# Two narrow attentions: a second, turned score product in place of the transposes of the probabilities

## The diff under test

Each tile is now scored twice. The first product, with queries on the partitions, serves only for the maximum (`maximum`). The maxima of a group of tiles (8 or 16) are transposed together, split into a high and a low half, and moved by SyncE into four spare rows of the queries, where the keys have rows of ones (`turn_shifts`, `place_shifts`). The second product has keys on the partitions, so it subtracts the maximum in the matmul itself and comes out turned (`turned_score`). ScalarE raises it without a bias or an accumulator and copies the high half from the result, one after the other (`exponent`, `high`), and GpSimd takes the low half (`low`). Two products, not three, make the output: the strip of values holds their high half, their low half and a column of ones beside one another, so that the sums of the probabilities come out as a row too. Three heads share a bank of the output; ScalarE saves it, SyncE moves its parts, and GpSimd adds the parts and multiplies by the inverted sums once for a half (`combine`). The hardware loops over the turns are written out. The keys hold the low half in 32 fewer rows, and the spare rows of the queries are filled with zeros by a move. Of the removed code only the constants are shown; the functions that went are above.

```diff
     HEADS, ROWS = shape.heads, shape.heads * W
     OT = H * W // ROWS
     HALF = HEADS * TPB
-    NP = BATCH * HALF
-    SDEEP, PDEEP, HDEEP = 4, 8, 2
-    PB, SB, TB, OB = 0, 1, 5, 7
+    EDEEP, PDEEP, TDEEP = 4, 7, 3
+    PB, SB, TB, OB = 0, 1, 3, 6
+    TRIO, PITCH = 3, 40
     STRIP = P
-    ZEROS = P - W
+    ZEROS = PITCH * (TRIO - 1)
     QUAD = 2 * W
     PAIRS = SLOTS // 2
+    QUERIES = BATCH if shape.keys_each else 2 * BATCH
+    GROUP = 2 * TILES * TPB
+    LEAD, PV = GROUP + 6, 5
+    AHEAD, PLACED, SPLIT = (26, 10, 14) if shape.keys_each else (12, 8, 10)
...
+                def move_queries(u, j):
+                    to = u % QUERIES
                     for pair in range(PAIRS):
+                        base = 2 * QUAD * pair
+                        sp.dma_start(queries_in[0:2 * QUAD, pair, j, to, :].bitcast(F32),
+                                     q[base:base + 2 * QUAD, j, :].bitcast(F32)).then_inc(placed, 16)
+                        for a in range(2):
+                            sp.dma_start(queries_in[2 * QUAD + W * a:2 * QUAD + W * (a + 1), pair, j, to, :].bitcast(F32),
+                                         q[base + QUAD * a:base + QUAD * a + W, j, :].bitcast(F32)).then_inc(placed, 16)
+                    sp.dma_start(queries_in[3 * QUAD:3 * QUAD + 4, :, j, to, :].bitcast(F32),
+                                 core.zeros[:, :, :]).then_inc(placed, 16)
+                def place(u):
...
+                        sp.wait_ge(st_done, HALF * (u - QUERIES + 1))
                     for j in range(STAGED):
+                        sp.wait_ge(ready, projection(u, j) + 1)
                         if is_key(j):
+                            move_keys(u % BATCH, placed)
                         else:
+                            move_queries(u, j)
+                def place_shifts(g):
+                    sp.wait_ge(m_ready, g + 1)
+                    for k in range(GROUP // TPB):
+                        b, s, r, to, _ = place_of(GROUP * g + TPB * k)
+                        for part, m in enumerate((m_hi, m_lo)):
+                            line = 3 * QUAD + 2 * (s % 2) + part
+                            sp.dma_start(queries_in[line:line + 1, s // 2, r, to, :].bitcast(F32),
+                                         m[TPB * k:TPB * (k + 1), g % 2, :].bitcast(F32)).then_inc(m_placed[g % 2], 16)
+                def move_outputs(w):
+                    for h in band_heads(w):
+                        at = PITCH * (h % TRIO)
+                        rows = slice(W * h, W * (h + 1))
+                        sp.dma_start(first[rows], o[at:at + W, w % 2, :]).then_inc(o_moved[w % 2], 16)
+                        sp.dma_start(rest[rows, :], o[at + W:at + 2 * W, w % 2, :]).then_inc(o_moved[w % 2], 16)
+                        sp.dma_start(core.totals[h:h + 1, :], o[at + 2 * W:at + 2 * W + 1, w % 2, :]).then_inc(o_moved[w % 2], 16)
+                def spread_sums(u):
+                    for w in (BANDS * (u + 1) - 2, BANDS * (u + 1) - 1):
+                        sp.wait_ge(o_moved[w % 2], 16 * moves_until(w))
+                    sp.dma_start(sums[:, :], core.totals[0:HEADS, :].unsqueeze(1).to_broadcast([HEADS, W, SEQ])).then_inc(sums_in, 16)
...
+                for s in range(STEPS):
+                    for u in range(1, HALVES):
+                        if s == HALF * u - PLACED:
+                            place(u)
+                    for g in range(ALL_TILES // GROUP):
+                        if s == GROUP * (g + 1) + 3:
+                            place_shifts(g)
+                    for w in range(BANDS * HALVES):
+                        if s == band_last(w) + LEAD + PV + 2:
+                            move_outputs(w)
+                        if s == band_last(w) + LEAD + PV + 3 and w % BANDS == BANDS - 1:
+                            spread_sums(w // BANDS)
...
+                def low(n):
+                    keep = queries_of(tile(n)[2])
+                    pool.wait_ge(pt_hi_ready, n + 1)
+                    G.tensor_tensor(pt_lo[:, n % PDEEP, 0:keep], grown[:, n % EDEEP, 0:keep],
+                                    pt_hi[:, n % PDEEP, 0:keep].bitcast(F32), ALU.subtract).then_inc(pt_ready, 1)
+                def combine(u):
+                    for w in (BANDS * (u + 1) - 2, BANDS * (u + 1) - 1):
+                        pool.wait_ge(o_moved[w % 2], 16 * moves_until(w))
+                    whole = y[:, u // BATCH, u % BATCH * SEQ:(u % BATCH + 1) * SEQ]
+                    G.tensor_tensor(whole, whole, rest[:, :], ALU.add).then_inc(added, 1)
+                    pool.wait_ge(added, u + 1)
+                    pool.wait_ge(inverted, u + 1)
+                    G.tensor_tensor(whole, whole, sums[:, :], ALU.mult).then_inc(combined, 1)
...
             @block.scalar
+                def exponent(n):
+                    keep = queries_of(tile(n)[2])
+                    act.wait_ge(st_done, n + 1)
+                    if n >= EDEEP:
+                        act.wait_ge(pt_ready, n - EDEEP + 1)
+                    nc.scalar.activation(grown[:, n % EDEEP, 0:keep], ps[:, TB + n % TDEEP, 0:keep], ACT.Exp).then_inc(grown_ready, 1)
...
+                    nc.scalar.activation(o[:, w % 2, :], ps[:, OB + w % 2, :], ACT.Identity).then_inc(o_saved, 1)
+                def high(n):
+                    keep = queries_of(tile(n)[2])
+                    if n >= PDEEP:
+                        act.wait_ge(pv_done, n - PDEEP + 1)
+                    act.wait_ge(grown_ready, n + 1)
+                    nc.scalar.activation(pt_hi[:, n % PDEEP, 0:keep], grown[:, n % EDEEP, 0:keep], ACT.Identity).then_inc(pt_hi_ready, 1)
...
+                for s in range(STEPS):
+                    if 0 <= s - LEAD < ALL_TILES:
+                        exponent(s - LEAD)
+                    if 0 <= s - LEAD < ALL_TILES:
+                        high(s - LEAD)
...
             @block.tensor
+                def turn_shifts(g):
+                    pe.wait_ge(shift_ready, GROUP * (g + 1))
+                    bank_free(pe, m_use(g))
+                    T.transpose(ps[0:GROUP, SB + m_use(g) % 2, 0:P], shift[:, g % 2, :], core.ident[:, :]).then_inc(m_turned, 1)
+                def turned_score(n):
+                    b, s, r, to, j = place_of(n)
+                    g = n // GROUP
+                    if n % GROUP == 0:
+                        pe.wait_ge(m_placed[g % 2], 16 * 2 * (GROUP // TPB) * (g // 2 + 1))
+                    if n == 0:
+                        pe.wait_ge(masks_made, 2)
+                    if n >= TDEEP:
+                        pe.wait_ge(grown_ready, n - TDEEP + 1)
+                    keep = queries_of(j)
+                    out = ps[:, TB + n % TDEEP, 0:keep]
+                    T.matmul(out, keys_in[:, s, b * SEQ + j * P:b * SEQ + (j + 1) * P],
+                             queries_in[:, s // 2, r, to, j * P:j * P + keep], start=True, stop=False, skip_group_check=True)
+                    if shape.window and keep > P:
+                        T.matmul(out[:, P:2 * P], core.ident_bf[:, :], window_t[:, :], start=False, stop=False,
+                                 skip_group_check=True)
+                    T.matmul(out[:, 0:P], core.ident_bf[:, :], causal_t[:, :], start=False, stop=True,
+                             skip_group_check=True).then_inc(st_done, 1)
+                def output(n):
+                    u, h, j = tile(n)
+                    b, s, r, to, j = place_of(n)
+                    w = band_of(n)
+                    begins, ends = n == 0 or band_of(n - 1) != w, n == band_last(w)
                     if n % HALF == 0:
+                        pe.wait_ge(strip_ready, u + 1 if shape.keys_each else min(u + 1, BATCH))
+                    if begins and w >= 2:
+                        pe.wait_ge(o_saved, w - 1)
+                    pe.wait_ge(pt_ready, n + 1)
+                    keep = queries_of(j)
+                    at = ((TPB * b + j) * SLOTS + s) * STRIP + ZEROS - (h % TRIO) * PITCH
+                    out = ps[:, OB + w % 2, j * P:j * P + keep]
+                    T.matmul(out, strip_hi[:, at:at + P], pt_hi[:, n % PDEEP, 0:keep], start=begins, stop=False,
+                             skip_group_check=True)
+                    T.matmul(out, strip_lo[:, at:at + P], pt_lo[:, n % PDEEP, 0:keep], start=False, stop=ends,
+                             skip_group_check=True).then_inc(pv_done, 1)
...
+                for s in range(STEPS):
+                    if s < ALL_TILES:
+                        score(s)
+                    for g in range(ALL_TILES // GROUP):
+                        if s == GROUP * (g + 1) + 1:
+                            turn_shifts(g)
+                    if 0 <= s - LEAD < ALL_TILES:
+                        turned_score(s - LEAD)
+                    if 0 <= s - LEAD - PV < ALL_TILES:
+                        output(s - LEAD - PV)
+                    if projected(s):
+                        project_half(*projected(s))
```

(163 more changed lines are left out.)

230 lines of the change are left out of this document (101 added, 129 removed).

## The computation

```python
# layer three: 16 query heads, 4 key heads, a key is seen from its own token up to 128 later
window = (j <= i) & (j >= i - 128)
scores = einsum('bhqd,bhkd->bhqk', q, k) / sqrt(16) + alibi + sliding   # alibi is 0 where j <= i
w = softmax(where(j > i, -inf, scores), axis=-1)
x = x + einsum('bhqk,bhkd->bhqd', w, v).reshape(B, S, 256) @ Wo

# layer seven: 32 score heads (16 of q1, 16 of q2), causal over all 512 tokens
q = concatenate([q1, q2], axis=1); k2 = repeat(k, 2, axis=1); v2 = repeat(v, 2, axis=1)
p = softmax(where(causal, einsum('bhqd,bhkd->bhqk', q, k2) / sqrt(16), min), axis=-1)
y = einsum('bhqk,bhkd->bhqd', p, v2); y1, y2 = y[:, :16], y[:, 16:]
x = x + (y1 - sigmoid(x @ Wlam) * y2).reshape(B, T, 256) @ Wo
```

## The kernel as it stood

| what | value |
|---|---|
| time, median of three runs | 2397.42 us (2395.88 to 2402.93) |
| the profiled execution's own time | 2402.48 us |
| its span in the trace | 2400.7 us |
| mean granted TensorE clock | 0.911 |
| TensorE busy, whole span | 1972.9 us (82%) |
| VectorE, ScalarE, GpSimd busy | 1425.2, 1167.3, 735.7 us |

### Its profile

How to read it: one execution, slowest core, us unless ns; L and a number is a source line. 1 busy time by engine, 2 the same in 40 slices (tenths; PEclk the granted TensorE clock), 3 DMA queues, 4 the chain that set the end, 5 groups by cost and what they waited for, 6 DMA issues and landing times. The chain is left out here.

```text
span 2400.7 us, 40406 instructions
## 1 busy us (share of the span) xinstructions
PE 1972.9 (82%) x12109; PEld 1644.2 (68%) x12109; DVE 1425.2 (59%) x4016; ACT 1167.3 (49%) x3316; POOL 735.7 (31%) x947
## 2 busy tenths in 40 slices
PE   2689998796588689999598599999987668888976
PEld 1568876695477668878498488788775447777763
DVE  6767776313478567776412566666655347777873
ACT  1245554121278235555221577777763237766751
POOL 0344443231155054444132000000012024544531
PEclk9689999798699689999799799999998779999998
DMA  0200000795111200000597100000000111111101
GB/s 25 97 1 1 1 1 3 276 331 178 36 28 27 97 1 1 1 1 1 198 327 242 37 14 13 13 20 28 0 27 0 47 44 36 28 41 39 29 1 42
DMA packets 103196, 140.15 MB, mean 58 GB/s; under 512 B 14022, under 2 KB 65772, under 8 KB 102508
## 3 DMA queue, kind: packets, MB, share of 16 engines
q1 hardware_dynamic: 96428, 123.90, 16.6%
q0 software_dynamic: 4416, 12.06, 1.4%
q10 hardware_dynamic: 2176, 2.10, 0.3%
HBM read 108.93 MB, written 11.27 MB: 50 GB/s over the span
## 5 line engine op out<-in xcount | busy, mean ns | idle before, releaser
L1870 POOL TENSOR_TENSOR prob<-prob,share 128x256 f32<-128x256 f32 (+3 forms) x384 | 253.8, 666 | 284.8 <-DVE share L2005 279.9
L845 POOL TENSOR_TENSOR prob<-prob,share 128x128 f32<-128x128 f32 (+3 forms) x256 | 184.3, 720 | 271.7 <-DVE share L899 270.9
L940 ACT ACTIVATE pt_hi<-ps 128x128 fp32r<-128x128 f32 (+3 forms) x256 | 112.1, 438 | 217.9 <-PE ps L994 217.5
L1917 ACT ACTIVATE prob<-ps,shift 128x256 f32<-128x256 f32 (+3 forms) x384 | 192.0, 500 | 47.1 <-DVE shift L1998 40.6
L2013 DVE TENSOR_TENSOR pt_lo<-ps,pt_hi 128x256 fp32r<-128x256 f32 (+3 forms) x384 | 173.9, 453 | 64.7 <-ACT pt_hi L1928 55.3
L1928 ACT ACTIVATE pt_hi<-ps 128x256 fp32r<-128x256 f32 (+3 forms) x384 | 157.9, 411 | 98.1 <-PE ps L2092 95.4
L892 DVE TENSOR_REDUCE shift<-ps 128x1 f32<-128x128 f32 (+3 forms) x256 | 125.1, 489 | 129.8 <-PE ps L986 123.9
L2092 PE MATMUL ps<-ident,prob 128*128 128x128 f32 x864 | 164.5, 282 | 40.3 <-DVE pt_lo L2013 30.2
L1998 DVE TENSOR_REDUCE shift<-ps 128x1 f32<-128x256 f32 (+3 forms) x384 | 172.4, 449 | 35.0 <-PE ps L2082 34.5
L984 PE MATMUL ps<-kt,qt 128*128 128x128 f32 (+3 forms) x512 | 185.0, 444 | 0.3 <-ACT prob L931 0.2
L1536 PE MATMUL ps<-xt,up 128*128 128x128 f32 x1472 | 175.3, 278 | 0.0
(11 more groups left out here) (451 smaller groups left out, 5516.6 us busy)
## 6 DMA issues: line engine op xcount, KB each, us to landing
up<-in_L_ffn_w SPq DMA_DIRECT2D x92, 512.0 KB, 6.0
dn<-in_L_ffn_w SPq DMA_DIRECT2D x46, 512.0 KB, 5.1
queries_in<-u SPq DMA_DIRECT2D x96, 128.0 KB, 2.3
keys_in<-u SPq DMA_DIRECT2D x80, 64.0 KB, 2.0
wq<-in_L_ffn_wq SPq DMA_DIRECT2D x2, 2048.0 KB
wo<-in_L_ffn_wo SPq DMA_DIRECT2D x2, 2048.0 KB, 15.6
given<-rows SPq DMA_DIRECT2D x4, 1024.0 KB
back<-made SPq DMA_DIRECT2D x8, 256.0 KB, 4.8
```

The source lines that it names most:

```text
L845: nc.gpsimd.tensor_tensor(prob[:, d, 0:keys(n)], prob[:, d, 0:keys(n)], share[:, d, :].to_broadcast([P, keys(n)]), ALU.mult).then_inc(p_no ...
L1870: nc.gpsimd.tensor_tensor(prob[:, d, 0:keys], prob[:, d, 0:keys], share[:, d, :].to_broadcast([P, keys]), ALU.mult).then_inc(p_normed, 1)
L1917: nc.scalar.activation(prob[:, n % PDEEP, 0:keys], ps[:, SB + n % SDEEP, 0:keys], ACT.Exp, bias=shift[:, n % SDEEP, :], accum_out=total[:, ...
```

## Measured

New time over old: 1.1083, so slower.

The changed kernel takes 2659.51 us (median of four runs, 2652.58 to 2665.16) against 2399.19 us for the kernel before on the same chip (2395.88 to 2402.93): ratio 1.1083, 95% interval 1.1049 to 1.1117. It is 260 us slower.

A forecast was written before the change was run, and what follows sets the result against it. SyncE's in-order queue was taken to set the end: wide stage 354 to 415 us, the other 145 to 175, about 90 us more, sum 2487 us. Predicted 2485 us, range 2380 to 2560.

The forecast's parts named there:

- Price and number of the moves: SyncE's queue, narrow attentions: 0.62 us to issue a move; 63 moves, 39 us, in a half of the wide stage.
- Engines alone: Narrow attentions: without the queue the engines would allow about 1.05 us a tile, 270 us for 256 tiles.
- the 51 us of accumulator reads: ScalarE, wide stage: removed reads take 51 us off, saved outputs add 14, so 251 falls to about 214 us.
- Length of a half: About 50 us a half in the wide stage (400 us), 20 to 21 in the other (165 us).
- a loss of 90 us: Both narrow attentions: wide stage 354 to 415 us, the other 145 to 175, about 90 us more.
- Start and end of the stages: Each stage starts some 6 us later for ones and zeros, ends with about 11 us of moves, sums and combining.
- The rival way out: Moves issue faster or hide; wide stage 310 us, other 145, kernel about 2355; faster by over 0.3% given 0.18.

## Review

### Why the prediction was right in its direction and about the queue, and too low in its size

In what follows the windowed stage is the attention of layer three, the wide stage that of layer seven; either works through eight halves. The shifts are the maxima that SyncE moves into the spare rows of the queries.

**What made the kernel slower.** The change gave SyncE's queue 744 moves in the two attentions, where it had 176, and put three stops of TensorE behind them: for the keys of the next half, for maxima that VectorE gives late because it waits for moved sums, and for the shifts. With everything that the engines compute kept but for the combining and the inversion, and the moves left out (those of queries and keys after the first two halves of either stage), the kernel took 2382.1 us, against 2659.5 with them and about 2397 for the kernel before: the moves, with the combining and the inversion that wait on them, cost 277 us, more than the whole loss of 260. By that comparison, between the first and the last score of the two stages, 169 us of the 280 between the spans are idle time of TensorE (147 and 56.5 us against 26 and 8) and 75 us are the lower clock that the stops bring (the same matmuls in 308.9 and 144.2 us, against 259.8 and 118.0); most of the rest lies in the last output products of each stage and behind them.

**Price and number of the moves (right).** The prediction took 0.62 us for a move and 63 moves for a half of the wide stage, and said that SyncE's queue and not an engine would set the end. The changed kernel issues 63 in a half, most of them in 0.42 to 0.68 us, shifts in 0.57. The queue was behind the loss, but not by being full: in one half of 65.6 us the moves took 36.

**Engines alone (nearly right).** The prediction allowed the engines 1.05 us a tile. Without the moves TensorE did 0.87 where nothing stopped it, and 1.12 over the wide stage with projections and start-up. ScalarE was to fall from 251 to 214 us in the wide stage by the 51 us of accumulator reads; it was busy for 249. In the kernel before, the groups of ScalarE there add up to 319 us against 251 of busy time, so they lie over one another and a group cannot be taken off whole. Nothing hung on that: taking away the high copies on ScalarE, 170 us of work, gave 10 us. So the clause of the change about who copies the high halves hardly touches the time; a copy on VectorE was not tried.

**Length of a half (the step that failed).** The prediction took 50 us for a half of the wide stage, 39 of them moves and 11 waiting, and 20 to 21 for the windowed one. Three halves in a row of the wide stage took 65.6, 61.1 and 65.8 us, in the first of them 36 us of moves and 29 in which the queue stood; the windowed ones took about 27.5. So the moves were priced well and the waiting around them was put far too low. From the short halves came a loss of 90 us, 170 too few, and a range that ended at 2560, 100 us under the result. The sum was also short by its own terms: it gave the stages 15 and 10 us beyond their halves, where the 6 us at the start and 11 at the end that it named come to 17 each; that is 9 us of the 170. Three things were left out of the half.

The first is the start of a half. The prediction named the 22 moves of queries and keys as something that delays the shifts, not as what the first score of the next half waits for. TensorE waited for them in all eight halves of the wide stage, 65.7 us in all: some 9 us at the start of the stage, and 7 to 11 us in each of the last six halves.

The second is VectorE. The prediction spoke of the moves' landing and of TensorE's wait for the shifts, but not of the inversion of the sums, which stands in VectorE's order ahead of the next maxima. Six times in the wide stage VectorE stood there with maxima behind it, 35 us in all, and then divided for 3.35 us each time. TensorE waited 82.8 us for maxima in both stages, 44 of them at these six places. Coming to the inversion (and GpSimd to the combining) six tiles later, with no move less, gave 65 us.

The third is the clock. The prediction took its times from a stage that ran at 0.96. In the wide stage each of the 13 stops of 7 to 11 us was followed by matmuls at a granted clock of 0.50, and both stages averaged 0.77. The 75 us of lower clock named above overlap with the other two, for the stops bring them. By the Trainium skill, page "TensorE: Matmul & The Clock Gate", section "What's actually happening", a gate passes half or all of the clock's pulses, according to how busy the engine has been; the trace, with 0.97 in the 7 us before one such stop and 0.50 after it, agrees.

**Start and end of the stages (small terms, a little low).** The prediction had each stage start some 6 us later: 8.1 and 7.6 measured. It had about 11 us of moves, sums and combining at the end: after the last output product of the wide stage the end of the kernel came 16.6 us later than before.

**The rival way out (did not come).** The prediction's strongest way to a faster kernel was that the stages ran at the engines' pace and took 310 and 145 us, 2355 us. Even with the queue empty the kernel took 2382: the wide stage did take 310.6 us from first score to last output, but the windowed one 140 against 137 before, and each start was some 11 us longer, of which up to 3.5 us are a fill that only that run had. So the design had little to win even without its moves, with the combining and the inversion left out as well.

**Why another issuer did not help.** With the three output moves of each head issued by ScalarE, TensorE's waits on SyncE's moves halved (keys 65.7 to 32.6 us, shifts 71.7 to 41.4), and the time stayed, 2665.9 us. The wait for the maxima stayed too (82.8 to 72.7 us), since the sums still had to land. Nine moves held ScalarE for 4.7 us between two exponents, and TensorE waited 27 us for exponents and 37 us for the split of the maxima behind it. Leaving those moves out, with the sums, the inversion and the combining, gave 166 us. That fits a cost of issuing which falls on whoever does it; how much of the lost gain is ScalarE's standing still and how much the sums' landing was not separated. By the Trainium skill, page "DMA: Bandwidth & Descriptors", section "Issuing engines are not separate DMA queues", moves started on several engines save only the time of the sequencer that starts them, which it calls usually small beside the transfer. This trace agrees that the time of issuing moves over (4.7 us of ScalarE for nine moves); but here it is not small: 0.6 us to issue stands beside 2.0 to 2.3 us to land in the kernel before, and there are 63 moves in a half.

What stays open: how the 166 us split between the moves of the outputs, the inversion (65 us came from its place alone) and the combining, and whether the moves of queries and keys alone would cost the remaining 41 us or so (112 us less the 71 that leaving out the shift moves gave in the full kernel); the parts overlap, so they need not add. Starting the 22 moves of a half earlier, which in this code needs a third buffer for the queries of the wide stage (`place` waits for the last turned score that reads the buffer), was not tried, nor was the late inversion together with fewer moves.

### What to carry to other kernels

Count the moves of a period, multiply by the time to issue one, and compare with the period, before counting what a change saves on the engines; then list every engine's instruction that waits on a landing, and see what stands behind it in that engine's own order. A queue need not be full to set the pace: here its moves took 36 of 65.6 us, and the rest was engines and queue waiting for one another in turn. A wait for a slow round trip belongs as late as its consumer allows: here six tiles later gave 65 of 260 us. And price TensorE's idle gaps twice, once as idle time and once for the slower clock after them.

### What the runs showed of the hardware

- A move issued by ScalarE holds it about as long as one holds SyncE: 0.45 to 0.61 us each, 4.7 us of idle time over nine.
- A move of one row of 2 KB (a shift, 0.57 us) costs as much to issue as one of 128 KB (0.5 to 0.6 us): between these the size of a move was no handle on its price.
- VectorE's reciprocal of 128x512 took 3.35 us, about five times its maximum over the same shape (0.69 us).
- GpSimd's subtraction of two full 128x512 tiles took 1.28 us, as its sum of two such tiles did in another stage before (1278 ns).
